# Context turned by a queue transfer of two float16 planes, with every engine's turn in a new order

### What does this kernel compute?

```python
h = tok_mlp(spectral(x))                # (16, 1024, 64)
# attention, one head, width 64: the normalised h is query, key and value
n = layernorm(h)
s = einsum('bnd,bmd->bnm', n, n) / sqrt(64)
h = h + einsum('bnm,bmd->bnd', softmax(s), n)
# per route_id (4 groups of 256 tokens in a batch): 1 of 16 experts + a shared one, 2 layers
n = layernorm(h)
f = relu(n @ Wi.T + bi)
for l in range(2):
    f = relu(f @ Ws[l].T + bs[l] + f @ Wr[l, e].T + br[l, e] + f)
h = h + f @ Wo.T + bo
```

### What does the change do?

The context of batches 0 to 13 is now split by VectorE into two float16 planes (the rounded value and the rest), turned by one queue transpose, and added up by GpSimd. VectorE then scales the sum as before. The exponentials get a bias of -8. The last two batches keep the transposes on TensorE. All five engines get another order within the turn, and the second normalisation of batch `i-1` now ends in turn `i+1` instead of turn `i`. Left out below are declarations and changes that concern the first and last turns alone.

```diff
+EXP_SHIFT = -8.0
 ...
+        ctx_part = at("ctx_part", [P, 2, HALF], F16, 28 * T)
+        ctx_turned = at("ctx_turned", [P, 2, HALF], F16, 30 * T)
 ...
+            def turned_ctx(b):
+
+                wait(sp, s_ctx, b + 1)
+                sp.sem_inc(s_turned, 1)
+                sp.dma_start_transpose(ctx_turned[:, :, :].rearrange("p s (j t) -> p (s j) t", t=P),
+                                       ctx_part[:, :, :].rearrange("p s k -> p (s k)")).then_inc(s_ctx_turned, 16)
+
 ...
-                if has(-4):
-                    turned_out(i - 4)
+                    turned_y(i - 2)
+                if has(-1) and not is_last(i):
+                    turned_ctx(i - 1)
                 later = has(1) and not (isinstance(i, int) and i == 0)
                 if later:
                     turned(i + 1, 1 - q)
+                if has(-4):
+                    turned_out(i - 4)
                 if later:
                     swap(i + 1, 1 - q)
-                if isinstance(i, int) and i == B1:
+                if isinstance(i, int) and i == 1:
+                    sp.wait_ge(s_table, TABLE_STEPS)
+                if has(-1) and not is_last(i):
+                    select(i - 1, 1 - q)
 ...
+            def add_ctx(b):
+
+                wait(pool, n2["cen"], b)
+                wait(pool, s_ctx_turned, b * 16 + 16)
+                pool.tensor_tensor(by_half(ctx_n[:, :]), by_place(0, ctx_turned), by_place(1, ctx_turned), ALU.add)\
+                    .then_inc(s_ctx_sum, 1)
+
 ...
+                following = has(1) and not (isinstance(i, int) and i == 0)
+                if following:
+                    rstd(0, n1, i + 1)
+                if has(-2):
+                    low_y(i - 2)
+                    middle(i - 2, batch(h_all, i - 2))
+                if following:
                     low_x(i + 1, 1 - q)
+                if has(-1) and not is_last(i):
+                    add_ctx(i - 1)
                 if has(-4):
                     add_low(i - 4)
                 if has(-1):
                     rstd(1, n2, i - 1)
+                if is_last(i):
                     low_y(i - 1)
-                if has(2):
-                    rstd(0, n1, i + 2)
-                if has(-1):
-                    wait(pool, n2["norm"], i)
 ...
                 if has(-1):
                     context(i - 1, 1 - q, LATE)
+                if has(-3):
+                    layer2(i - 3, 1 - q, (ps_a, ps_b))
+                if has(0):
+                    scores(i, q, 1)
+                if is_last(i):
+                    ctx_transposes(i - 1)
+                if has(0):
+                    context(i, q, (0, 1))
                 if has(-2):
                     inner(i - 2)
                 if has(0):
-                    scores(i, q, 1)
-                if has(-1):
-                    ctx_transposes(i - 1)
+                    scores(i, q, 2)
+                    context(i, q, (2, 3))
                 if has(-3):
-                    wait(pe, s_h1, 2 * (i - 1))
-                    layer2(i - 3, 1 - q, (ps_a, ps_b))
-                if has(0):
-                    scores(i, q, 2)
-                    context(i, q, EARLY)
-                if has(-3):
-                    wait(pe, s_ctxn, i)
+                    if is_last(i):
+                        pe.wait_ge(s_ctxn, i)
+                    wait(pe, s_y, i - 3)
                     outer(i - 3, ps_c)
                 if has(0):
                     scores(i, q, 3)
-                if isinstance(i, int) and i == B1:
+                if has(-2):
+                    layer1(i - 2, q, (ps_a, ps_b))
+                if is_last(i):
                     y_transposes(B - 4, ps_c)
-                if has(-2):
-                    wait(pe, s_h3, 4 * (i - 2))
-                    layer1(i - 2, q, (ps_a, ps_b))
 ...
+                    act.activation(probs[:, c, :], ps_s[:, c % 2, :], ACT.Exp, scale=float(D) ** -0.5, bias=exp_shift[:, :],
 ...
                 if has(0) and not begun:
                     exps(i, q, 0)
+                if has(-3):
+                    relus2(i - 3, 1 - q, (ps_a, ps_b))
+                if has(0):
+                    exps(i, q, 1)
                 if has(2) and not begun:
                     square(n1, xsq, i + 2)
                 if has(-2):
                     inner_relus(i - 2)
                 if has(0):
-                    exps(i, q, 1)
+                    exp_chunks(i, q, (4,))
                 if has(-1):
                     square(n2, ysq, i - 1)
-                if has(-3):
-                    relus2(i - 3, 1 - q, (ps_a, ps_b))
                 if has(0):
-                    exps(i, q, 2)
-                if has(-3):
-                    add_bo(i - 3, ps_c[:, :])
-                if has(0):
+                    exp_chunks(i, q, (5,))
                     exps(i, q, 3)
                 if has(-2):
                     relus1(i - 2, q, (ps_a, ps_b))
+                if has(-3):
+                    add_bo(i - 3, ps_c[:, :])
 ...
+            def ctx_parts(b):
+
+                wait(dve, s_pv, 8 * (b + 1))
+                wait(dve, s_ctx_turned, b * 16)
+                dve.tensor_copy(ctx_part[:, 0, :], ps_o[:, :]).then_inc(s_ctx_hi, 1)
+                wait(dve, s_ctx_hi, b + 1)
+                dve.tensor_tensor(ctx_part[:, 1, :], ps_o[:, :], ctx_part[:, 0, :], ALU.subtract).then_inc(s_ctx, 1)
 
 ...
-                dve.tensor_tensor(by_half(ctx_n[:, :]), halves(ps_c[:, :]), rd, ALU.mult).then_inc(s_ctxn, 1)
+                if is_last(b, 2):
+                    dve.wait_ge(s_ctxt, b - B2 + 1)
+                    rd = rdenom[:, :].rearrange("p (f j) -> p f j", f=2).unsqueeze(3).to_broadcast([P, 2, NT // 2, D])
+                    dve.tensor_tensor(by_half(ctx_n[:, :]), halves(ps_c[:, :]), rd, ALU.mult).then_inc(s_ctxn, 1)
+                else:
+                    wait(dve, s_ctx_sum, b + 1)
+                    dve.tensor_tensor(tiles(ctx_n[:, :]), tiles(ctx_n[:, :]), over_d(rdenom[:, :]), ALU.mult).then_inc(s_ctxn, 1)
                 wait(dve, s_ctxn, b + 1)
                 dve.tensor_tensor(batch(h_all, b), batch(h_all, b), ctx_n[:, :], ALU.add).then_inc(n2["cen"], 1)
 
 ...
             def turn(i, q, has):
                 if has(-3):
-                    for f in range(2):
-                        high2(i - 3, 2 * f, 2)
-                        low2(i - 3, 2 * f, 2)
+                    high2(i - 3, 0, 2)
+                    low2(i - 3, 0, 2)
+                if has(-2):
+                    norm_y(i - 2)
+                if has(-3):
+                    high2(i - 3, 2, 2)
+                    low2(i - 3, 2, 2)
                 begun = isinstance(i, int) and i == 0
                 if begun:
                     experts_to_table(2 * CHUNK)
@@ -1284,28 +1347,28 @@
                     assert made[0] == TABLE_STEPS, made[0]
                 if has(2) and not begun:
                     centre(i + 2)
-                if has(-1):
+                if is_last(i):
                     ctx_out(i - 1)
-                if has(1) and not (isinstance(i, int) and i == 0):
+                elif has(-1):
+                    ctx_parts(i - 1)
+                if has(1) and not begun:
                     norm_x(i + 1, 1 - q)
+                if has(-4):
+                    split_y(i - 4)
                 if has(-1):
                     attended(i - 1, 1 - q)
                 if has(-2):
-                    high1(i - 2, 0, 2)
-                    low1(i - 2, 0, 2)
+                    for f in range(2):
+                        high1(i - 2, 2 * f, 2)
+                        low1(i - 2, 2 * f, 2)
                 if has(-1):
                     squares(1, n2, i - 1, ysq)
-                if has(-2):
-                    high1(i - 2, 2, 2)
-                    low1(i - 2, 2, 2)
                 if has(-4):
                     result_turned(i - 4, q)
                 if has(2) and not begun:
                     squares(0, n1, i + 2, xsq)
-                if has(-1):
+                if is_last(i):
                     norm_y(i - 1)
-                if has(-3) and not (isinstance(i, int) and i == B1):
-                    split_y(i - 3)
```

More of the change, by code:

```diff
@@ L178, in tower @@
         ctx_n = sb("ctx_n", [P, NT * D])
+        exp_shift = sb("exp_shift", [P, 1])
         yn = sb("yn", [P, NT * D])
@@ L237, in tower @@
         s_ctx = sem("s_ctx")
+        s_ctx_hi = sem("s_ctx_hi")
+        s_ctx_turned = sem("s_ctx_turned")
+        s_ctx_sum = sem("s_ctx_sum")
         s_ctxt = sem("s_ctxt")
@@ L313, in load_rows, with by_place, is_last @@
                 eng.dma_start(mlp_x[quad * P // QUADS:(quad + 1) * P // QUADS:P // QUADS // ROWS, :, :], tokens[quad]).then_inc(s_rows, 16)
-        def by_place(part):
-            return y_turned[:, part, :].rearrange("p (j f d) -> p f j d", f=2, d=D)
+        def by_place(part, turned=y_turned):
+            return turned[:, part, :].rearrange("p (j f d) -> p f j d", f=2, d=D)
+        def is_last(i, n=1):
```

(40 more changed lines are left out.)

### Where does the old version spend its time?

How to read it: one execution, slowest core, us unless ns; L and a number is a source line. 1 busy time by engine, 2 the same in 40 slices (tenths; PEclk the granted TensorE clock), 3 DMA queues, 4 the chain that set the end, 5 groups by cost and what they waited for, 6 DMA issues and landing times.

```text
span 342.1 us, 7276 instructions
## 1 busy us (share of the span) xinstructions
PE 332.7 (97%) x2122; PEld 139.0 (41%) x2122; DVE 264.3 (77%) x454; ACT 254.2 (74%) x495; POOL 153.7 (45%) x159
## 2 busy tenths in 40 slices
PE   6989999999999999999999999999999999999995
PEld 2424333333443434443434444434443434343553
DVE  7899958647676888787988798878888896846563
ACT  1268796668787979788787878787878787777772
POOL 4201321173645465647373737383647465613210
PEclk9999999999999999999999999999999999999998
DMA  5400230044343535454545453544454545544303
GB/s 178 146 27 3 45 81 0 2 92 136 89 117 95 122 89 145 103 131 115 131 92 154 92 153 90 145 101 130 90 152 94 152 92 144 124 131 137 86 0 92
DMA packets 76682, 35.02 MB, mean 102 GB/s; under 512 B 65686, under 2 KB 74456, under 8 KB 76536
## 3 DMA queue, kind: packets, MB, share of 16 engines
q1 hardware_dynamic: 74916, 32.13, 37.9%
q0 software_dynamic: 192, 2.25, 1.8%
q10 hardware_dynamic: 1556, 0.43, 0.5%
HBM read 2.74 MB, written 4.46 MB: 21 GB/s over the span
## 4 chain that ended last, share of the span: by engine, by line
PE 88%; DVE 8%; ACT 1%; issue 1%; DMA 0%; SPq 0%; DVEq 0%; ACTq 0%
PE ps_o L649 34%; PE ps_s L599 26%; PE ps_a L677 3%; PE ps_c L712 3%; PE ps_c L657 3%; PE ps_a L695 2%; PE ps_b L698 2%; PE ps_a L698 2%; PE ps_b L695 2%; PE ps_a L696 2%; PE ps_b L696 2%; PE ps_o L634 1%; PE ps_a L634 1%; DVE table L1104 1%; PE ps_s L787 1%
## 5 line engine op out<-in xcount | busy, mean ns | idle before, releaser
L907 ACT ACTIVATE probs<-ps_s 128x1024 f32<-128x1024 f32 x128 | 130.6, 1036 | 10.7 <-PE ps_s L599 8.3
L649 PE MATMUL ps_o<-probs,xn 128*64 128x512 f32 x512 | 118.0, 599 | 0.0
L599 PE MATMUL ps_s<-lo_hi,hi_lo 64*128 64x512 f16 x256 | 76.7, 378 | 0.0
L599 PE MATMUL ps_s<-hi_lo,lo_hi 64*128 64x512 f16 x256 | 75.8, 378 | 0.0
L505 POOL TENSOR_TENSOR lnstat<-lnstat,minus_half 128x8 f32<-128x8 f32 x31 | 60.9, 1964 | 2.4
L649 PEld LDWEIGHTS ps_o<-probs,xn 128*64 128x64 f32 x512 | 33.5, 136 | 66.7 <-issue 60.7
L1214 DVE SCALAR_TENSOR_TENSOR h_lo<-h_hi,h 128x512 f16<-128x512 f16 x56 | 46.1, 822 | 5.8
L511 POOL TENSOR_TENSOR hl<-xn,hl 128x512 f16<-128x512 f32 x16 | 18.6, 1160 | 68.2 <-DVE hl L1190 68.2
L599 PE MATMUL ps_s<-hi_lo 64*128 64x512 f16 x128 | 48.1, 376 | 0.0
L599 PE MATMUL ps_s<-lo_hi 64*128 64x512 f16 x128 | 48.1, 376 | 0.0
L1209 DVE TENSOR_SCALAR h_hi<-h 128x512 f16<-128x512 f32 x56 | 31.1, 555 | 16.4 <-ACT h L930 16.4
(11 more groups left out here) (207 smaller groups left out, 592.9 us busy)
## 6 DMA issues: line engine op xcount, KB each, us to landing
wsel<-table SPq DMA_DIRECT2D x56, 193.0 KB, 2.2
lo_hi<-hi_lo SPq DMA_DIRECT2D x32, 128.0 KB, 2.3
out_h<-y_out SPq DMA_DIRECT2D x15, 256.0 KB, 2.6
stage<-in_experts POOLq DMA_DIRECT2D x1, 2064.0 KB, 8.0
wide<-stage SPq DMA_DIRECT2D x8, 129.0 KB, 2.1
hi_lo<-hl SPq DMA_TRANSPOSE x16, 3.1
out_h<-y_out SPq DMA_DIRECT2D x4, 64.0 KB, 1.9
yn_t<-hl SPq DMA_TRANSPOSE x15, 3.1
```

The lines of the kernel that those rows point to most:

```text
L599: m = pe.matmul(ps_s[:, c % 2, f * HALF:(f + 1) * HALF], keys[f][:, c * P:(c + 1) * P], queries[f][:, f * HALF:(f + 1) * HALF], start=(n = ...
L649: m = pe.matmul(ps_o[f * D:(f + 1) * D, :], xn[:, q, c * D:(c + 1) * D], probs[:, c, f * HALF:(f + 1) * HALF], start=(c == 0), stop=(c == ...
L907: act.activation(probs[:, c, :], ps_s[:, c % 2, :], ACT.Exp, scale=float(D) ** -0.5, accum_out=denom[:, q, c:c + 1]).then_inc(s_exp, 1)
```

### How fast was the old version?

| | us |
|---|---|
| time, median of 3 runs | 344.11 (343.95 to 344.30) |
| the profiled execution's own time | 344.23 |
| its span in the trace | 342.1 |
| TensorE busy | 332.7 (97%) |
| VectorE busy | 264.3 (77%) |
| ScalarE busy | 254.2 (74%) |
| GpSimd busy | 153.7 (45%) |

### What did the forecast say?

The prediction took TensorE to bound the kernel and summed 344.1 - 7.6 (transposes) + 2.6 (waiting) + 0.5 (end) = 339.6 us, stated as 339.3. It gave 8 times in 10 between 335.2 and 345.5 us.

### Faster or slower?

Slower: a run takes 1.9% more time than it did.

The changed kernel takes 350.47 us, the median of 4 runs (349.35 to 352.56), against 344.18: the ratio is 1.0191 with a 95% interval of 1.0158 to 1.0223, so it is slower by 6.3 us. The runs also spread over 3 us, where those of the kernel before spread over 0.4; the slowest of the four has a mean granted clock of 0.994, the others 0.997 and 0.998.

A forecast was written before the change was run, and what follows sets the result against it.

The forecast's parts named there:

- The bound before: Stretch from 180 to 220 us: TensorE bounds the kernel, busy all 40.00 us, with a turn of 17.59 us.
- What the change removes: TensorE's four context transposes a turn: 0.54 us in each of fourteen batches, 7.6 us that could go.
- the charge of 0.2 us a turn for TensorE waiting and 0.5 us for the end: TensorE waiting for the context or accumulator, 2.6 us in all; at the end, two second normalisations in one turn, 0.5 us.
- 5.8 foreseen: Context's way back: two VectorE operations (1.4 us), a transpose (3.1 us) and GpSimd's addition, some 5.8 us instead of 2.
- The way to the other side: VectorE becomes the bound: 15.5 us work plus 2.5 us waits, turn 18.0 us, about 350 us; slower overall had 0.20.

### Why was the prediction wrong?

- **The bound before** was named rightly: TensorE worked without a hole, 17.66 us a turn.
- **What the change removes** was priced rightly and stood for too much. Four transposes were put at 0.54 us a turn, 7.6 in all; put back into the changed kernel they took 0.59 us a turn on TensorE. But with all contexts turned on TensorE again and the new order kept, the kernel took 352.83 us against 350.47, so the queue transfer as a whole saved only 2.4 us.
- **The main cause of the slowdown is the new order of the turns, and not the transfer by itself.** That same run is 8.6 us slower than the kernel before, with no queue transfer of the context in it. Some 0.2 us a turn of this are its own, as TensorE waits there for a copy that the changed kernel does not have. The changed kernel shows the order more directly. With one operation of ScalarE (the square of the second normalisation) moved behind the next exponential, and the transfer kept, the last turn started at 300.93 us, where the changed kernel starts it at 304.12 and the kernel before at 301.39. So the transfer and the rest of the order together cost nothing up to there once that one operation stood elsewhere; the other 3.8 us come from the last turn and what follows it.
- **The step that failed** is the charge of 0.2 us a turn for TensorE waiting and 0.5 us for the end. It was sized on a turn of the loop, and the waiting is about right there: scores lost 0.24 us a turn to waits. Cutting the context of four chunks into two pieces, which had no term, lost another 0.16, so a turn fell by 0.19 us and not by 0.54 - 0.2 = 0.34. By these terms turns 1 to 4 should have won 1.4 us and turns 5 to 14 3.4, and the end should have lost 0.5. Measured, the first turns lost 4.2, turns 5 to 14 won 1.5, and the last turn with the end lost 3.8. (In the sum, 0.2 us for fourteen turns are 2.8 us and not 2.6, and its 339.6 was given as 339.3; beside 11 us neither matters.)
- **In the first turns** the context comes back 5.9 us after VectorE begins to split it (64.19 to 70.08), for 5.8 foreseen, but VectorE has little else to do there and stands 3.31 us. The prediction saw that the second square stands behind the attended sum, and did not follow who stands behind the square. ScalarE's order has it between two exponentials, so TensorE stood 1.7 us in turn 1 and 1.1 in turn 2. With the square moved behind the next exponential, turn 5 started 2.7 us earlier in the trace and the kernel took 348.82 us. Of the 4.2 us lost there, 1.8 remain when the context is turned on TensorE, so that part is order and bias, and the rest is the longer way meeting the order.
- **At the end** 0.5 us was foreseen for two normalisations in one turn. The new place of one ScalarE operation alone, the output bias of batch 12 behind all exponentials, made TensorE stand 2.4 us, and two late transfers 1.1 and 0.6. Putting that bias and one normalisation back gave 1.4 us (349.04 us), and in its trace the loss from the last turn on fell from 3.8 to 1.9. The rest is likely the square of batch 14, 4.5 us later in its turn; that is read from the trace, not shown by a run. In half the runs of the kernels with that stop of 2.4 us, TensorE's mean granted clock was lower (0.992 to 0.995 for 0.997 or more); in one trace the fall behind the stop cost another 1.7 us. The prediction had no term for this.
- **The bias on the exponentials** had no term either. It lengthens each from 1.04 to 1.12 us; without it the kernel took 349.38 us, 1.1 less, and its last turn started 1.6 us earlier.
- **The way to the other side** that was named, VectorE as the bound with a turn of 18.0 us and 350 us in all, gave the measured time by chance. The loop's turn got shorter, to 17.47 us. VectorE is busy 15.2 us a turn there and waits 1.36 for the turned context. But with the square moved, a VectorE reduction put ahead of that wait nearly halved it and left the turn at 17.45, so it does not set it.

Four things stay open: what holds the loop turn 0.2 us above the 17.26 that TensorE needs in its shorter turns; the transfer alone in the old order, which was not tried; the moved square together with the old order of the end, which was not tried either; and the spread between runs that the clock does not explain.

### What carries over to other kernels?

Cost a new order for the first and the last turns by themselves; a loop turn hides a longer way back, because every engine has other work, and a filling turn does not. In a fixed order, ask of each piece what it waits for and who stands behind it: an off-path operation placed one slot early made TensorE wait. A piece taken off a full engine is worth its time only if the pieces left on it keep their size and their neighbours. A stop of a full engine can cost more than its length: read the granted clock behind it, and compare two traces stretch by stretch before an edit is given the whole difference.

### What did the runs show of the hardware?

A bias given as a column of 128 values made an exponential of 128x1024 elements longer by 87 ns, from 1036 to 1123, and leaving it out gave 1033. The Trainium skill, "ScalarE: Activation LUTs", section "What ACT_TABLE_LOAD costs", states about 93 ns for each such pointer operand; the traces, with 87 and 90 ns, agree.

VectorE's subtraction with two inputs from SBUF took 0.69 us alone and up to 1.65 us while GpSimd worked. Three rows from the loop of the changed kernel show it:

```profile
188.36 1.27 POOL L538 TENSOR_TENSOR hl<-xn,hl 128x512 f16<-128x512 f32 x1 [1.27 <-DVE hl L1237]
...
188.65 1.53 DVE L1284 SCALAR_TENSOR_TENSOR y_part<-y_part,y_t 128x512 f16<-128x512 f16 x1
...
193.59 0.69 DVE L1261 SCALAR_TENSOR_TENSOR h_lo<-h_hi,h 128x512 f16<-128x512 f16 x1
```

The first subtraction starts in GpSimd's instruction and ends about 0.55 us behind it; the second meets none. Of the 41 such subtractions between 146 and 287 us, the 25 that start outside GpSimd's instructions of 512 columns took 0.69 us, and the 16 that start inside one ended 0.55 us behind it every time. The Trainium skill, "SBUF — State Buffer", section "SBUF: two separate sides", calls the port pair of these two engines an exclusive lock for whole instructions; the rows agree with that, as the subtraction's end follows GpSimd's and not its own start.

TensorE's granted clock can fall in the middle of a busy stretch, behind one stop. In the kernel with the second square behind the next exponential TensorE stood 2.37 us, ran four transposes, and its clock then fell from 2.4 to 1.2 GHz for 3.41 us; sixteen context matmuls took 5.26 us, for 3.59 at the higher clock. The same stop of 2.37 us was followed by no such fall in the trace of the changed kernel, and the four runs of the kernel with the square moved have mean clocks of 0.992, 0.993, 0.997 and 1.000: executions of one kernel differ in this.
